# A state-space mixer's loop over pairs of chunks, written out on all five engines

### What does this kernel compute?

```python
xz = xseq @ in_proj_w.T
xin, z = jnp.split(xz, 2, axis=-1)
u = silu(conv3(xin) + conv_b)                 # 3 taps along the sequence
dbc = u @ x_proj_w.T                          # dt, B, C
dt = softplus(dt @ dt_proj_w.T + dt_proj_b)
A = -jnp.exp(A_log)

def step(h, inp):
    dt_t, B_t, C_t, u_t = inp
    dA = jnp.exp(dt_t[..., None] * A)
    h = dA * h + (dt_t * u_t)[..., None] * B_t[:, None, :]
    y = jnp.einsum('bdn,bn->bd', h, C_t)
    return (h, y)
...
y = (y + u * D) * silu(z)
return y @ out_proj_w.T
```

### Which lines change?

On all five engines the loop of the kernel's program becomes a loop of Python, run when the program is built: its seven passes (six on SyncE) stand one behind the other. The loop's variable becomes an integer, so that the counts that semaphores are waited for and the DRAM addresses are constants. There is no jump back in the mixer any more. Tiles, instructions on data, their order on each engine, and semaphores stay.

```diff
-            with sp.Fori(0, B - 2) as i:
+            for i in range(0, B - 2):
                 chunk(i, 1, True, True, True)
                 chunk(i + 1, 0, True, True, True)
...
-            with pe.Fori(0, NCHUNK // 2 - 1) as i:
+            for i in range(0, NCHUNK // 2 - 1):
                 scan(i, 1, True, True)
                 scan(i + 1, 0, True, True)
...
-            with act.Fori(0, NCHUNK // 2 - 1) as i:
+            for i in range(0, NCHUNK // 2 - 1):
                 scan(i, 1, True, True)
                 scan(i + 1, 0, True, True)
...
-            with pool.Fori(0, NCHUNK // 2 - 1) as i:
+            for i in range(0, NCHUNK // 2 - 1):
                 scan(i, 1, True, True)
                 scan(i + 1, 0, True, True)
...
-            with dve.Fori(0, NCHUNK // 2 - 1) as i:
+            for i in range(0, NCHUNK // 2 - 1):
                 scan(i, 1, True, True)
                 scan(i + 1, 0, True, True)
```

### Where does the old version spend its time?

One profiled execution on the slowest core, in us unless ns is written; L12 is line 12 of the kernel. 1 busy time (PEld: TensorE's weight loads), 2 busy tenths in 40 slices (PEclk: granted clock), 3 DMA queues, 4 the chain that ended last, 5 costly groups with the idle time before them and its releaser, 6 DMA issues. The chain is left out here.

```text
span 3722.0 us, 55510 instructions
## 1 busy us (share of the span) xinstructions
PE 3314.4 (89%) x16194; PEld 2289.1 (62%) x16194; DVE 3316.2 (89%) x3482; ACT 2736.9 (74%) x5266; POOL 2573.8 (69%) x2045
## 2 busy tenths in 40 slices
PE   5989889898989889898989989898789998889997
PEld 3666555565566656565655656666557776556776
DVE  3999999998999899999989999999976887976886
ACT  5978787787879778877878797788755654775653
POOL 3898988989898888989898988989931111461100
PEclk7999999999999999999999999999999999989999
DMA  4020211202020211202020202202030113641112
GB/s 135 10 94 18 94 65 40 86 18 87 19 94 19 95 35 69 87 18 86 19 95 14 99 32 73 86 18 78 29 100 18 69 53 128 239 177 51 69 36 86
DMA packets 81627, 254.93 MB, mean 68 GB/s; under 512 B 15212, under 2 KB 24044, under 8 KB 71044
## 3 DMA queue, kind: packets, MB, share of 16 engines
q1 hardware_dynamic: 80516, 249.84, 18.6%
q10 hardware_dynamic: 768, 1.05, 0.1%
HBM read 208.93 MB, written 41.95 MB: 67 GB/s over the span
## 5 line engine op out<-in xcount | busy, mean ns | idle before, releaser
L956 POOL TENSOR_TENSOR slot<-dtu,b_rep 128x512 f32<-128x512 f32 x1056 | 1329.7, 1279 | 240.1 <-PE ysum L454 239.5
L454 PE MATMUL ysum<-ident,slot 128*128 128x128 f32 x6144 | 847.2, 283 | 128.2 <-DVE slot L1065 78.5
L454 PEld LDWEIGHTS ysum<-ident,slot 128*128 128x128 f32 x6144 | 726.5, 146 | 359.7 <-issue 183.2
L754 ACT ACTIVATE state<-dt,aneg 128x512 f32<-128x512 f32 x1056 | 718.8, 688 | 235.2 <-DVE slot L1065 189.1
L966 POOL TENSOR_TENSOR slot<-slot,c_rep 128x512 f32<-128x512 f32 x672 | 851.4, 1279 | 18.6 <-ACT carry L763 9.5
L1065 DVE TENSOR_TENSOR slot<-state,c_rep 128x512 f32<-128x512 f32 x864 | 578.5, 671 | 0.0
L1057 DVE TENSOR_TENSOR_SCAN slot<-state,carry,slot 128x512 f32<-128x512 f32 x288 | 360.9, 1267 | 28.8 <-issue 17.4
L1057 DVE TENSOR_TENSOR_SCAN slot<-state,slot 128x512 f32<-128x512 f32 x288 | 343.5, 1207 | 25.8 <-ACT state L754 22.5
L745 ACT ACTIVATE slot<-dt,aneg 128x512 f32<-128x512 f32 x480 | 334.1, 710 | 8.8 <-PE ysum L454 8.8
L572 PE MATMUL state<-diag_b,dtu_t 128*128 128x128 f32 x2304 | 314.5, 281 | 13.2 <-ACT carry L763 13.2
L1614 ACT ACTIVATE hid<-ph_l,bias_l 128x512 f32<-128x512 f32 x240 | 165.0, 691 | 204.1 <-PE ph_l L1425 202.7
(11 more groups left out here) (269 smaller groups left out, 6195.2 us busy)
## 6 DMA issues: line engine op xcount, KB each, us to landing
c_rep<-rows_of_b_and_c SPq DMA_DIRECT2D x64, 1024.0 KB, 4.8
xres_l<-between_layers SPq DMA_DIRECT2D x18, 1536.0 KB, 10.0
b_rep<-rows_of_b_and_c SPq DMA_DIRECT2D x32, 768.0 KB, 4.1
xn_l<-between_layers SPq DMA_DIRECT2D x13, 1536.0 KB, 6.5
b_rep<-rows_of_b_and_c SPq DMA_DIRECT2D x16, 1024.0 KB, 4.6
between_layers<-y SPq DMA_DIRECT2D x10, 1536.0 KB, 6.4
xn<-in_x SPq DMA_DIRECT2D x16, 768.0 KB, 4.5
xres<-in_x SPq DMA_DIRECT2D x16, 768.0 KB, 4.5
```

Source lines behind the costliest of these rows:

```text
L454: last = mm(ysum[:, cols], slot[:, (NS * k + n) % SLOTS, cols], ident[:], start=first and j == 0, stop=final, is_transpose=True, skip_grou ...
L754: af(state[:, (NS * k + n) % BANKS], dt[:, k], ACT.Exp, scale=aneg[:, k, n:n + 1]).then_inc(exp_done, 1)
L956: tt(slot[:, q % SLOTS], dtu[:, k % 2], b_rep[:, b_row(n)], ALU.mult).then_inc(dbu_done, 1)
```

### What were the times without the change?

| | before |
|---|---|
| time, median of 3 | 3725.31 us (3724.97 to 3727.15) |
| the profiled execution: time, span | 3724.7 us, 3722.0 us |
| VectorE busy | 3316.2 us (89%) |
| TensorE busy | 3314.4 us (89%), mean granted clock 0.958 |
| ScalarE busy | 2736.9 us (74%) |
| GpSimd busy | 2573.8 us (69%) |
| DMA, mean over the span | 68 GB/s |

### What happened to the run time?

The kernel now needs 1.1% less time.

The changed kernel takes 3685.97 us (median, 3684.14 to 3687.91), the kernel before 3726.23 us beside it; the ratio is 0.9891, 95% interval 0.9874 to 0.9908. About 40 us are gone.

What follows compares the result with a forecast made beforehand. VectorE was taken to set the pace, with only its idle time able to go: 26.5 + 15 - 1 = 41 us, 3725 - 41 = 3684 us, 8 times in 10 between 3666 and 3704 us.

Steps and rivals of the forecast that it cites:

- VectorE's idle time at six jumps: At six starts of a pass VectorE's first scan idles 4.2 to 4.9 us; all 26.5 us were to go.
- VectorE's whole idle time in a pass: In the loop VectorE is busy for all but some 18 us of the 337 us of a pass.
- The wait for TensorE's turned y: Some 3 us after a pass's first scan, VectorE's wait shrinks 2 to 3 us per jump, 15 us in all.
- A little comes back inside the chunks: VectorE's waits for TensorE's drive inside the chunks may grow by a few microseconds; 1 us taken in the sum.
- Written-out code costs nothing: Straight code ran at full pace where the loop is entered, so fetching the added code brings no charge.
- The rival: Longer code arrives too late, two jump-sized stalls per pass, another 26 us, near 3752 us; slower was given 0.05.

### Why was the prediction right, point by point?

The forecast of 3684 us met 3686 us. The main cause of the gain is that the engines stood idle at the loop's jump back, because the code at the loop's head had to be loaded first, and that VectorE, which sets the pace, waited for its own jump and then for TensorE's. With loops, registers and jumps all kept but each jump announced by an instruction at the head of the pass, the kernel took 3688.9 us beside 3724.5 us, and VectorE's 26.5 us of idle time at the jumps were gone. In the kernel before a packet of TensorE's code is loaded within each of its six idle stretches at the jumps; with the jump announced it is loaded 4.4 to 7.2 us ahead of VectorE's first scan, while the pass still runs.

The mechanism was right, and that the forecast came within 2 us is partly luck. Its terms give 26.5 + 15 - 1 = 40.5 us; the trace shows 36.6 us of shorter waits in their place, and the two profiled spans differ by 35.9 us. So the sum was some 4 us too high, and the medians, 40 us apart, happen to hide it.

- **VectorE's idle time at six jumps, 26.5 us: right.** It is gone to the last microsecond. The trace put a part of it down to ScalarE; the forecast read both as one event, and the first scan of a pass was indeed idle for much the same time whichever engine was named. Its 4.2 to 4.9 us were a little narrow: the first of the six was 3.5 us. VectorE's whole idle time in a pass, read as some 18 us, is 20 us (337.3 less 317.3 busy); the sum does not use it.
- **The wait for TensorE's turned y: right, and a little too high.** Shortly behind the first scan of a pass VectorE waits for the y of the chunk before, which TensorE has to turn. The forecast counted on 15 us of this going, 2 to 3 us at each of the six jumps; 27.5 us became 15.1, so 12.4 went, 2.1 us at each. It gave TensorE's lost time in the jump as the reason, which is a part of it: with 3.2 us of idle time the granted clock fell from 1.00 to 0.50 (2.4 to 1.2 GHz), and six matmuls took 5.49 us instead of 2.74. The 13 waits that stay are 1.1 to 1.3 us each, the price of any border between chunks.
- **A little comes back inside the chunks: right, mis-sized.** The forecast spoke of a few microseconds but took 1 us into its sum; VectorE's waits for the input of the recurrence that TensorE makes (the drive) grew by 3.8 us (49.1 to 52.9). Six passes come out at -26.5 - 12.4 + 3.8 = -35 us, and small rows of a further 1.5 us make it -36.6.
- **Written-out code costs nothing: right.** It was argued from the loop's entry, where no jump is taken and VectorE idled 3.2 us in 180. The rival, a stall of the jump's size at a second place in each pass and 3752 us, did not come: no idle time of VectorE in these passes is put down to "issue" any more, and the bytes of code loaded fell from 4.04 to 3.10 MB.
- **What the sum did not say: its terms belong together.** They were added as if each engine's jump could be removed for itself. With VectorE's loop alone written out the kernel took 3721.3 us (ratio 0.9994, 0.9982 to 1.0007), with TensorE's alone 3715.3 us, with both 3696.2 us. With VectorE's alone, 22 of its 26.5 us came back as waits for ScalarE (12.7 us) and for the turned y (38.1 us instead of 28.8, from 100 to 2580 us). The sum was right only because all engines were changed at once.
- **Constants instead of register counts: little or nothing.** The kernel with the announced jump keeps the registers and comes within 3 us of the changed one. With the jump removed and registers kept, as loops of one pass, it took 3694.9 us, 9 us more than the changed kernel, with longer waits for TensorE's drive; whether the registers, the greater amount of code or its placing cause these 9 us stays open, as does how the jumps of ScalarE, GpSimd and SyncE share the 10 us that remain where only TensorE and VectorE are written out.

The Trainium skill, "Runtime: NRT & Kernel Launch", section "Instruction fetch mechanics", says that a taken branch to code outside the two pages held makes the engine wait until the target page is loaded. The traces agree, with 3.5 to 4.9 us on VectorE and 3.2 to 4.5 us on TensorE at the six jumps, and none of it on VectorE where the jump was announced. The Trainium skill, "Advanced Engine Details and Errata", section "Control Flow Timing", gives a compare-and-branch about 0.1 us; that is not what the jump between two passes cost here, 3.5 to 4.9 us on VectorE.

### What carries over to other kernels?

Look for idle stretches put down to "issue" on the first instruction of a loop's pass, on every engine; several engines have them at the same moment, so they overlap, and taking one engine's away shows little until the others' go too. Price them on the engine that sets the pace, by its idle time at the jump (here 4.4 us) and by what its next wait loses through the other engines' jumps and TensorE's lower clock afterwards (here 2.1 us), times the number of jumps back (six). If the code grows too long to be written out, announcing the jump at the head of the pass brought nearly the same (0.9911 against 0.9891, with overlapping intervals).

### What did the runs show of the hardware that was not expected?

Writing the loop out makes less code to load: TensorE's queue (the one that changes when TensorE's loop alone is written out) went from 2.46 to 2.13 MB. Loops of one pass, with nearly as many instructions executed as before (55,271 and 55,510), loaded 137 packets there and the loop 150. If a pass once loaded had been kept, the loop would have needed far fewer; so it is loaded anew in every pass, with some two packets more for each of the six jumps (13 / 6). Over both code queues the changed kernel loaded 64 bytes for each instruction executed (3.10 MB for 48,453), the loops of one pass also 64 (3.54 MB for 55,271), and the loop 73 (4.04 MB for 55,510).

The granted clock of TensorE fell to 0.50 with an idle stretch of 3.2 us at the jump, and 5.5 us later it was near full again (0.96 in the next 5 us); in the changed kernel, busy through the same border, it was 1.00. It falls away from jumps too: in the changed kernel it was 0.53 from 881.0 to 888.2 us, behind a wait of 2.15 us inside a chunk, and the mean over the whole execution hardly moved (0.958 before, 0.960 after, in the profiled executions). The change took low stretches away from the place where VectorE waits for TensorE, not from the kernel as a whole.
